# A perceiver block: score and probability work in half-columns at the turn of the cross-attention, the first context chunk loaded in four transfers, and wider GpSimd sums

### What is the reference?

```python
x = x + xattn(layernorm(x), ctx, ctx, lens, lens, W, b)   # 512 queries, 8192 keys, width 512
x = x + attn(layernorm(x), W_attn, W_proj)                # 16 heads, causal, decay after softmax
x = x + ffn(layernorm(x), ...)                            # soft mixture: 8 experts x 256 slots, hidden 2048

# xattn
scores = einsum('bqd,bkd->bqk', Q, K) * scale
scores = where((qpos >= len) & (kpos >= len), -1e13, scores)
out = einsum('bqk,bkd->bqd', softmax(scores, axis=2), V) @ W.T + b

# ffn
xn = rmsnorm(x, gamma); sn = rmsnorm(slot_embeds, slot_gamma)   # x / max(norm, 1e-12) * sqrt(512) * gamma
logits = einsum('bnd,esd->bnes', xn, sn)
dispatch = softmax(logits, axis=1); combine = softmax(logits over all slots)
slots = einsum('bnd,bnes->besd', xn, dispatch)
out = combine @ (gelu(slots @ w1 + b1) @ w2 + b2)
```

### What does the change do?

- The first context chunk comes in four transfers, one for each tile of 128 keys (the host lays them out so), the first two ahead of rows 256 to 511 of x; its splits are reordered to match, and two of the 22 opening filling matmuls go.
- Scores of the last chunk are made for the left 256 queries first, then for the right 256. The left maximum is reduced and spread while TensorE makes the right scores, and the values are multiplied by the left probabilities of chunk 0 before the right ones.
- Two value chunks (16 and 17) are loaded and split ahead instead of one; chunk 17's products are now made tile by tile too. The transposes of the last score tile go, and the filling matmuls of the turn fall from 20 to 4.
- GpSimd adds the probabilities 2048 columns at a time into four columns of partial sums, folded at the end, and the combine rows 1024 at a time.
- The RMS norm's factor is made by two VectorE instructions on small columns instead of five.

```diff
@@ -75,23 +75,24 @@
-AHEAD = N_VAL + 1
-AHEAD_BUFFER, AHEAD_LOAD, AHEAD_SPLIT = WBUFS, 4, 8
+AHEAD = [N_VAL, N_VAL + 1]
+AHEAD_LOAD = {4: N_VAL, 11: N_VAL + 1}
+AHEAD_SPLIT = {7: N_VAL, 14: N_VAL + 1}
 EXPERT_BUFFERS = [1 - N_EXP % 2, N_EXP % 2, 2, 3]
-    if n < AHEAD:
+    if n < N_VAL:
         return n % 2
-    if n == AHEAD:
-        return AHEAD_BUFFER
+    if n in AHEAD:
+        return WBUFS + n - N_VAL
     return (n + 1) % 2 if n < N_EXP else EXPERT_BUFFERS[(n - N_EXP) % WBUFS]
-    return n + 1 if n < AHEAD else n
+    return n + 1 if n < N_VAL else n + 1 - len(AHEAD)
...
@@ -248,18 +250,20 @@
-        raw = [raw_2[:, u, :] for u in range(2)] + [view(A, 4 * u, 4, F32, CT * 512) for u in (0, 1, 3)]
+        raw = [raw_2[:, u, :] for u in range(2)] + [view(A, 4 * u, 4, F32, CT * 512) for u in (0, 1, 3, 3)]
         w = [[x_[:, u, :, :] for x_ in (whi_2, wlo_2)] for u in range(2)]
-        w += [[view(A, 8 + 4 * u + 2 * i, 2, F16, CT, 512) for i in range(2)] for u in (0, 1, 0)]
+        w += [[view(A, at + 2 * i, 2, F16, CT, 512) for i in range(2)] for at in (8, 12, 8, 4)]
+        pp = [w[0] if j == 0 else pp_ring[j % 2] for j in range(KC)]
-        raw_loaded = [sem(f"raw_loaded{u}") for u in range(WBUFS + 1)]
+        raw_loaded = [sem(f"raw_loaded{u}") for u in range(WBUFS + len(AHEAD))]
         ahead_hi = sem("ahead_hi")
         wq_scaled = sem("wq_scaled")
+        first_loaded = [sem(f"first_loaded{k}") for k in range(CT)]
         first_hi = sem("first_hi")
...
@@ -383,14 +390,28 @@
-        raw_0 = raw[0].rearrange("p (c n) -> p c n", c=DC)
+        MAX_BANK, LEFT_BANK = (6, 0), 7
+        def half_bank(h, k):
+            return k if h else CT + k
+        raw_0 = raw[0].rearrange("p (k c n) -> p k c n", k=CT, c=DC)
-        PIECES = [(0, slice(0, NQ // 2)), (0, slice(NQ // 2, NQ))] + [(k, slice(0, NQ)) for k in range(1, CT)]
-        LAST_PIECE = len(PIECES) - 1
+        LEFT, RIGHT = slice(0, NQ // 2), slice(NQ // 2, NQ)
+        PIECES = ([(k, LEFT) for k in range(CT)] + [(k, RIGHT) for k in range(CT)]
+                  + [(CT + k, slice(0, NQ)) for k in range(CT)])
+        LAST_PIECES = [2 * CT - 1, 3 * CT - 1]
+        def piece_mark(i, of_piece, of_chunk):
+            if i in LAST_PIECES:
+                return of_chunk, LAST_PIECES.index(i) + 1
+            return of_piece, i + 1 - sum(last < i for last in LAST_PIECES)
...
@@ -419,18 +440,31 @@
                     sp.wait_ge(split_lo, splits(before))
-                if n == AHEAD:
+                if n == AHEAD[0]:
                     sp.wait_ge(turned, QT)
+                if n == AHEAD[1]:
+                    sp.wait_ge(ahead_lo, 1)
                 sp.dma_start(raw[u], src).then_inc(raw_loaded[u], 16)
             sp.dma_start(x_nat[:, 0, :], x_rows[:, 0, :]).then_inc(x_loaded[0], 16)
-            for t in range(1, QT):
+            def load_x(t):
                 sp.dma_start(x_nat[:, t, :], x_rows[:, t, :]).then_inc(x_loaded[t], 16)
-                if t == 1:
-                    sp.dma_start(cst[:, C_ID:C_ONE], consts[0][:, C_ID:C_ONE]).then_inc(const_loaded, 16)
-            load(0)
+            def load_first(k):
+                cols = slice(512 * k, 512 * (k + 1))
+                sp.dma_start(raw[0][:, cols], ctx_stream[0][:, cols]).then_inc(first_loaded[k], 16)
+            load_x(1)
+            sp.dma_start(cst[:, C_ID:C_ONE], consts[0][:, C_ID:C_ONE]).then_inc(const_loaded, 16)
+            load_first(0)
+            load_first(1)
+            load_x(2)
+            load_x(3)
+            load_first(2)
+            load_first(3)
             sp.dma_start(lens_i[:, :], lens.partition_broadcast(P)).then_inc(lens_loaded, 16)
...
@@ -516,14 +550,17 @@
             nc.gpsimd.memset(warm, 1.0).then_inc(warm_ready, 1)
-            nc.gpsimd.memset(run_sum[:, :], 0.0).then_inc(sum_kept, 1)
-            pool.wait_ge(p_lo, 2)
-            for tile in range(KT):
-                if tile % CT == 0:
-                    pool.wait_ge(exp_done, tile // CT + 1)
-                pool.wait_ge(sum_kept, tile + 1)
-                nc.gpsimd.tensor_tensor(run_sum[:, :], run_sum[:, :], S[:, tile, :], ALU.add).then_inc(sum_kept, 1)
+            pool.wait_ge(products, products_after(N_VAL + 1))
+            for j in range(1, KC):
+                pool.wait_ge(exp_done, j + 1)
+                if j > 1:
+                    pool.wait_ge(sum_kept, j - 1)
+                other = flat(S[:, 0:CT, :]) if j == 1 else sum_4
+                nc.gpsimd.tensor_tensor(sum_4, other, flat(S[:, CT * j:CT * (j + 1), :]), ALU.add).then_inc(sum_kept, 1)
+            pool.wait_ge(sum_kept, KC - 1)
+            nc.gpsimd.tensor_tensor(sum_4[:, 0:1024], sum_4[:, 0:1024], sum_4[:, 1024:2048], ALU.add).then_inc(sum_kept, 1)
+            pool.wait_ge(sum_kept, KC)
+            nc.gpsimd.tensor_tensor(run_sum[:, :], sum_4[:, 0:512], sum_4[:, 512:1024], ALU.add).then_inc(sum_kept, 1)
...
@@ -585,34 +622,40 @@
+            def first_high(k):
+                act.wait_ge(first_loaded[k], 16)
+                nc.scalar.activation(first_tile(w[0][0], k), raw_0[:, k, :, :], ACT.Copy, scale=UP).then_inc(
+                    first_hi if k < CT - 1 else split_hi, 1)
             square_root(halves[0])
+            first_high(0)
+            first_high(1)
             turn_hi("x", 0, qT[0])
-            act.wait_ge(raw_loaded[0], 16)
-            for k in range(CT):
-                nc.scalar.activation(first_tile(w[0][0], k), first_tile(raw_0, k), ACT.Copy, scale=UP).then_inc(
-                    first_hi if k < CT - 1 else split_hi, 1)
+            first_high(2)
+            first_high(3)
             square_root(halves[1])
-            for n in range(1, N_VAL + 1):
+            for n in range(1, N_VAL):
                 hi_part(n)
-                if n == AHEAD_SPLIT:
-                    hi_part(AHEAD)
+                if n in AHEAD_SPLIT:
+                    hi_part(AHEAD_SPLIT[n])
             nc.scalar.activation(table[:, 0:1], exp_up[:, 0:1], ACT.Exp)
-            for i, (k, cols) in enumerate(PIECES):
-                act.wait_ge(*((tile_shifted, i + 1) if i < LAST_PIECE else (shifted, 1)))
-                nc.scalar.activation(S[:, k, cols], S[:, k, cols], ACT.Exp, bias=exp_up[:, 0:1],
-                                     scale=DOWN / D ** 0.5).then_inc(tile_exp if i < LAST_PIECE else exp_done, 1)
-                act.wait_ge(*((tile_exp, i + 1) if i < LAST_PIECE else (exp_done, 1)))
-                nc.scalar.activation(pp[0][0][:, k, cols], S[:, k, cols], ACT.Copy).then_inc(
-                    tile_hi if i < LAST_PIECE else p_hi, 1)
+            for i, (tile, cols) in enumerate(PIECES):
+                if i == CT:
+                    hi_part(N_VAL + 2)
+                act.wait_ge(*piece_mark(i, tile_shifted, shifted))
+                nc.scalar.activation(S[:, tile, cols], S[:, tile, cols], ACT.Exp, bias=exp_up[:, 0:1],
+                                     scale=DOWN / D ** 0.5).then_inc(piece_mark(i, tile_exp, exp_done)[0], 1)
+                act.wait_ge(*piece_mark(i, tile_exp, exp_done))
+                nc.scalar.activation(pp[tile // CT][0][:, tile % CT, cols], S[:, tile, cols], ACT.Copy).then_inc(
+                    piece_mark(i, tile_hi, p_hi)[0], 1)
...
@@ -653,10 +695,11 @@
                     slots_turned_high(j - 12)
-                if 4 <= j < KC - 1:
+                if j == 1 or 4 <= j < KC - 1:
                     exponentials(j + 1)
-                hi_part(N_VAL + j + 1)
-                if j < 4:
+                if j > 1:
+                    hi_part(N_VAL + j + 1)
+                if 2 <= j < 4:
                     exponentials(j + 1)
...
@@ -969,44 +1016,78 @@
-            for j in range(KC):
+            for j in range(KC - 1):
                 keep_scores(CT * j)
                     keep_scores(CT * j + k)
-                if j < KC - 1:
-                    keep_maximum(CT * j + CT - 1)
-                if j + 1 == AHEAD_SPLIT:
-                    lo_part(AHEAD)
-            dve.wait_ge(scores_kept, KT)
-            for u in range(2):
-                dve.wait_ge(stat_mm, u + 1)
-                last = nc.vector.tensor_reduce(col[:, u, :], psum[:, u, :].rearrange("p (a n) -> p a n", a=QT), AX.X, ALU.max)
-            link(last)
-            nc.vector.tensor_tensor(rcol[:, :], col[:, 0, :], col[:, 1, :], ALU.max).then_inc(stat_dve, 1)
-            dve.wait_ge(stat_mm, 3)
+                keep_maximum(CT * j + CT - 1)
+                if j + 1 in AHEAD_SPLIT:
+                    lo_part(AHEAD_SPLIT[j + 1])
+            last_tiles = range(KT - CT, KT)
+            def keep_half(h, k):
+                tile, cols = last_tiles[k], (LEFT, RIGHT)[h]
+                dve.wait_ge(*((products, tile + 1) if h else (left_mm, k + 1)))
+                nc.vector.scalar_tensor_tensor(
+                    S[:, tile, cols], qneg[:, cols], kmask[:, tile:tile + 1], psum[:, half_bank(h, k), cols],
```

(216 more changed lines are left out.)

16 lines of the change are left out of this document (7 added, 9 removed).

### What does the profiler show before the change?

One profiled execution on the slowest core, in us unless ns is written; L12 is line 12 of the kernel. 1 busy time (PEld: TensorE's weight loads), 2 busy tenths in 40 slices (PEclk: granted clock), 3 DMA queues, 4 the chain that ended last, 5 costly groups with the idle time before them and its releaser, 6 DMA issues.

```text
span 804.6 us, 12823 instructions; the slowest of 8 cores (802.0 to 804.6 us)
## 1 busy us (share of the span) xinstructions
PE 781.0 (97%) x5316; PEld 486.4 (60%) x5316; DVE 607.1 (75%) x686; ACT 449.9 (56%) x617; POOL 223.3 (28%) x117
## 2 busy tenths in 40 slices
PE   7999999999999999999988989999999999999997
PEld 4644444444444444457456656555688888888885
DVE  4877787776887998978599888666786866685662
ACT  3211211125465888634589746554786776686763
POOL 0000000000999999941057602310800000000000
PEclk9999999999999999999999999999999999999999
DMA  6623233220375535432840001001636367447710
GB/s 182 226 104 105 105 104 104 98 95 19 107 234 172 182 124 202 157 137 104 185 131 2 2 1 53 1 1 53 209 105 190 115 220 260 141 146 240 218 46 14
DMA packets 18201, 98.51 MB, mean 122 GB/s; under 512 B 2400, under 2 KB 2912, under 8 KB 7776
## 3 DMA queue, kind: packets, MB, share of 16 engines
q1 hardware_dynamic: 18144, 97.69, 36.6%
HBM read 93.23 MB, written 0.26 MB: 116 GB/s over the span
## 4 chain that ended last, share of the span: by engine, by line
PE 86%; DVE 6%; ACT 4%; issue 2%; DMA 1%; SPq 1%; DVEq 0%; ACTq 0%
PE psum L1394 27%; PE psum L1396 27%; PE psum L1395 27%; ACT A L705 2%; DMA raw<-in_ctx_stream 1%; SPq L486 1%; PE psum L1598 1%; DVE A L1117 1%; PE psum L1795 1%; PE psum L1673 1%; PE psum L1409 1%; PE psum L1424 1%; DVE S L918 0%; PE psum L1799 0%; DVE A L1197 0%
## 5 line engine op out<-in xcount | busy, mean ns | idle before, releaser
L569 ACT ACTIVATE whi<-raw 128x2048 f16<-128x2048 f32 x51 | 97.2, 1906 | 185.6 <-PE psum L1396 156.7
L525 POOL TENSOR_TENSOR run_sum<-run_sum,S 128x512 f32<-128x512 f32 x64 | 142.5, 2227 | 204.7 <-DVE A L1017 198.8
L888 DVE SCALAR_TENSOR_TENSOR wlo<-raw,whi 128x2048 f16<-128x2048 f32 x50 | 120.6, 2412 | 43.8 <-ACT whi L569 43.7
L1394 PE MATMUL psum<-whi,A 128*128 128x512 f16 x272 | 103.1, 379 | 0.8 <-DVE A L918 0.7
L1394 PE MATMUL psum<-A,whi 128*128 128x512 f16 (+1 forms) x272 | 100.5, 370 | 3.5 <-DVE wlo L927 3.5
L1396 PE MATMUL psum<-whi,A 128*128 128x512 f16 x272 | 103.1, 379 | 0.0
L1395 PE MATMUL psum<-wlo,A 128*128 128x512 f16 x272 | 103.1, 379 | 0.0
L1395 PE MATMUL psum<-A,whi 128*128 128x512 f16 (+1 forms) x272 | 100.5, 369 | 0.0
L1396 PE MATMUL psum<-A,wlo 128*128 128x512 f16 (+1 forms) x272 | 100.4, 369 | 0.0
L1394 PE MATMUL psum<-S,whi 128*128 128x256 f16 (+1 forms) x304 | 84.6, 278 | 0.3 <-DVE S L918 0.3
L1395 PE MATMUL psum<-S,whi 128*128 128x256 f16 (+1 forms) x304 | 84.6, 278 | 0.0
(11 more groups left out here) (198 smaller groups left out, 1535.4 us busy)
## 6 DMA issues: line engine op xcount, KB each, us to landing
raw<-in_ctx_stream SPq DMA_DIRECT2D x31, 1024.0 KB, 5.1
raw<-in_first_stream SPq DMA_DIRECT2D x16, 1024.0 KB, 11.5
A<-in_first_stream SPq DMA_DIRECT2D x16, 1024.0 KB, 15.9
S<-in_second_stream SPq DMA_DIRECT2D x8, 1024.0 KB, 6.9
raw<-in_square_stream SPq DMA_DIRECT2D x5, 1024.0 KB, 5.0
S<-in_slot_embeds SPq DMA_DIRECT2D x4, 1024.0 KB, 9.0
S<-in_slot_turned SPq DMA_DIRECT2D x4, 1024.0 KB, 8.4
S<-A SPq DMA_DIRECT2D x32, 128.0 KB, 2.3
```

The lines of the kernel that those rows point to most:

```text
L525: nc.gpsimd.tensor_tensor(run_sum[:, :], run_sum[:, :], S[:, tile, :], ALU.add).then_inc(sum_kept, 1)
L569: nc.scalar.activation(flat(w[u][0]), raw[u], ACT.Copy, scale=1.0 if n == N_WQ else UP).then_inc(ahead_hi if n == AHEAD else split_hi, 1)
L888: nc.vector.scalar_tensor_tensor(flat(w[u][1]), raw[u], UP, flat(w[u][0]), ALU.mult, ALU.subtract).then_inc(ahead_lo if n == AHEAD else sp ...
L1394: nc.tensor.matmul(out_, lhs[0], rhs[0], start=start, stop=False)
```

### How long did it take before?

| | us |
|---|---|
| median of 3 runs | 807.87 (807.43 to 808.23) |
| the profiled execution's own time | 806.77 |
| its span on the slowest core (core 5) | 804.6 |
| spans of the eight cores | 802.0 to 804.6 |

### What was predicted before the run?

The prediction took TensorE, busy 97% of the span, to bound the kernel; gains of 3.0 us at the start, 3.6 at the turn and 0.5 in the RMS norm summed to 7.1, giving 801.0 us, range 798.2 to 804.0.

### Faster or slower?

Slower: a run takes 1.8% more time than it did.

The changed kernel took 822.1 us (runs of 821.38 to 822.76) against a median of 807.87 us before; the ratio is 1.0175, with a 95% interval of 1.0158 to 1.0192. It is slower by 14 us. Executions in which the cores of one die showed a lower clock and took some per cent longer (three of six here, at 835 to 887 us, and one of six before, at 942 us) are left out of every time and ratio in this document.

The account below looks back on a forecast made before the run.

Parts of the forecast that it names:

- GpSimd's wider additions of the probabilities: GpSimd's sums in the value chunks: said to touch no wait of TensorE, so nothing was counted for them.
- The start: Kernel start, wait for the first context tile and slow score matmuls: 3.0 us of 5.2 to be saved.
- The turn: From the last score matmul's slot to the second value chunk: 7.6 us lost, of which 3.6 to be gained.
- The RMS norm: Three small instructions leave a chain that holds TensorE for 1.3 us: a gain of 0.5 us.
- The rival named in the prediction: After the turn, crowded VectorE and longer GpSimd additions make value chunks wait 5 us or more: 809 us; slower, chance 0.04.

### Why was the prediction wrong: the width of GpSimd's additions sets how long VectorE is shut out?

**The main cause.** The prediction was 801.0 us, and 822.1 came. It counted nothing for GpSimd's wider additions of the probabilities, since no wait of TensorE named them. That step failed, and it decides the result. Between the third value chunk and the end of the values the changed kernel took 168.05 us where the old one took 149.83 (medians of the eight cores): 18.2 us lost. With only these additions widened, and started after the second value chunk as in the change, the old kernel took 821.8 us against 807.2 (ratio 1.0185), as much as the whole change costs (1.0175). With only them undone, the changed kernel took 809.1 us against 806.8 (ratio 1.0028), and without any additions 803.2 (ratio 0.9955), with its value chunks back at 149.83 us. In the old kernel the wide additions cost the value chunks 14.8 us, in the changed one 18.2; where these 3.4 us come from was not isolated.

**The mechanism.** GpSimd's additions and the VectorE instructions with both inputs in SBUF did not run together in these traces; the second to come waited until the first had ended. VectorE's low part of 2048 probabilities took 2.28 us with GpSimd idle, 3.36 us at most beside additions of 512 columns, 4.46 us beside 1024 and 6.60 us beside 2048; alone, such additions take 1.27, 2.35 and 4.54 us. VectorE's shift, which reads PSUM, took the same 2.27 to 2.29 us beside all of them (in the changed kernel as below), and an instruction on 16 columns, which reads one tile only, took 4.50 us beside a wide addition, so two inputs in SBUF are not the only case. The Trainium skill says this of the port pair that the two engines share ("SBUF — State Buffer", section "Who interferes with whom"): an exclusive lock, where the second to issue fully blocks until the first is done, and an instruction with two SBUF inputs contends with a GpSimd one that reads SBUF. The trace agrees: beside 2048 columns the low part lost up to 4.3 us, and one such addition alone took 4.54 us. The Trainium skill's "GPSIMD Engine Reference", section "Elementwise — side-by-side cycle accounting", has 4497 ns for an addition of 2048 columns; here one alone took 4.54 us.

```profile
L1093 DVE TENSOR_TENSOR S<-S,psum x14: 2273/2278/2289, 196.6 to 338.2; 128x2048 f32<-128x2048 f32 x14
```

**How that reached TensorE.** VectorE has three instructions of 2.2 to 2.3 us in most value chunks (four in three late ones), and a chunk is 10.36 us of matmuls; 512-column additions add about 1 us to a blocked one, which fits. In the changed kernel the first five wide additions ran back to back, made the split of the values last 6.0 us and the low part behind it 6.6; five VectorE instructions in a row took 19.1 us from 207.26 us on. TensorE waited 12.3 us in six waits for low parts. The other 5.9 of the 18.2 us (168.05 - 149.83 - 12.3, all three on cores with the median duration) are mostly matmuls at half speed behind three of the waits, where the timeline has them 0.43 us apart instead of 0.215. The granted clock is 0.83 over the 10 us from 216, 0.89 over the 14 from 236 and 0.89 over the 15 from 345, which makes 4.9 us by an estimate from these three figures:

```profile
219.91 0.59 PE L1469 MATMUL psum<-whi,A 128*128 128x512 f16 x1 [3.09 <-DVE A L1098]
220.29 0.63 PE L1470 MATMUL psum<-wlo,A 128*128 128x512 f16 x1
220.72 0.63 PE L1471 MATMUL psum<-whi,A 128*128 128x512 f16 x1
```

**Bandwidth is not it.** Four additions of 512 columns move what one of 2048 moves, yet with 512 columns, same buffers and same start, TensorE waited for no low part. And with full-width additions, each held until VectorE had made its low part, every low part took 2.28 to 2.29 us.

**The start: 3.0 us were forecast, nothing came.** The prediction found 5.2 us there (3.46 of waiting and the slow running of the first 24 score matmuls; from its own figures they make 5.1) and expected the context's early transfers to save 3.0. The scores of chunk 1 began at 25.06 us, before at 24.40 (medians; single cores lie between 23.0 and 27.1 in both). The first quarters of the context did come early (VectorE made the first low part at 7.93 us, before at 13.27), but the third quarter of x slipped from 8.27 us to 11.44 us. VectorE works in order and stood 2.82 us in front of its statistics, with the second tile's low part and the low parts of the transposed x behind them. TensorE started at 13.98 us instead of 14.11, and the 24 matmuls took 4.29 us again (4.28 before). The prediction saw this order, and priced it far too low.

**The turn: 3.6 us were forecast, 4.46 came.** From chunk 1's scores to the third value chunk the changed kernel took 179.29 us instead of 183.75, the same in all cores. The prediction left 4.0 us of the 7.6 lost there: 2.0 of transposes, spreads and filling, and 2.0 of new waiting. The pieces of the right half kept TensorE waiting 0.24 us only; by difference, the rest took about 3.0 us. So the number is near in part because the two errors are opposite.

**The RMS norm: 0.5 us were forecast.** The prediction took three small instructions off a chain that holds TensorE. That shortened VectorE's chain from 0.98 to 0.39 us in each half, and TensorE's idle time behind it fell from 1.3 to 0.7 us and from 0.8 to 0.2. Yet from GpSimd's split of W_q to the end the medians are 444.94 us after and 444.53 before, so nothing of it is left. The traces show where it went: at the first attention head VectorE stands for a transfer, and the wait of TensorE behind that was 0.4 to 0.7 us in the eight cores before and is 1.2 to 2.5 us after (1.0 to 2.4 without GpSimd's additions, so these are not its cause). Why that transfer comes later was not isolated.

**The sum.** 0.7 later at the start, -4.5 at the turn, +18.2 in the values and +0.4 behind them make 14.8 us by the medians of the stages, and 14 were measured. The rival named in the prediction, that crowding on VectorE and longer GpSimd additions make the value chunks wait, comes nearest, but its 809 us was 13 us short, and it had the turn's pieces as the first cause.

**What the width was to cure.** The narrow additions are themselves close to a limit: 64 of them, 1.27 us alone and 2.3 us on average beside VectorE, take 148 to 149 us, about as long as the values. Once the turn is shorter, TensorE waited 2.7 us for the sum with the old additions, 5.2 us with narrow ones started later, and 11.0 us where wide ones were held back. So of the 4.5 us gained at the turn none reached the end; only without any additions did the kernel get faster (803.2 us).

### What carries over to other kernels?

Where GpSimd and VectorE both work from SBUF, count the length of one GpSimd instruction as the delay that VectorE can suffer each time, and compare it with VectorE's slack in a step; fewer and longer instructions have less busy time, and each shuts VectorE out for longer. Narrower isn't always better either: in the changed kernel the values from the third chunk on took 157.05 us with 512 columns, 155.31 with 1024 and 168.05 with 2048 (in the whole time the first two, at ratios 1.0049 and 1.0030, are within each other's interval). Such a cost can't be seen in the busy shares or in the waits before the change: look at the spread of one instruction's duration (2.29 to 3.37 us here), which showed that it was being shut out already. And a chain that runs beside the bottleneck and ends just in time, like these sums, becomes the wait as soon as the work ahead of it is shortened.

### What did the runs show of the hardware?

- An instruction's own size didn't bound what it lost: 16 columns took 4.50 us in VectorE beside a 2048-column GpSimd addition, 0.17 us where none ran.
- Both engines lose: GpSimd's additions took 6.5 us instead of 4.54 while VectorE had work queued, so the two took turns instruction by instruction.
- A wait of 3.09 us of TensorE was followed by matmuls 0.43 us apart instead of 0.215, at a granted clock of 0.83 over the 10 us from 216, so for a part of them at the lower of its two levels (1.2 and 2.4 GHz). The same came behind the waits of 2.56 and 2.62 us in these value chunks (granted clock 0.62 from 246 to 250 us, 0.65 from 345 to 348) and not behind those of 1.00, 1.07 and 1.95 us. So three of the six waits cost more than they lasted.
